# Second layer's attentions: two heads per transpose, and 112 keys contracted at once

**Trace summary.** How to read it: one execution, slowest core, us unless ns; L and a number is a source line. 1 busy time by engine, 2 the same in 40 slices (tenths; PEclk the granted TensorE clock), 3 DMA queues, 4 the chain that set the end, 5 groups by cost and what they waited for, 6 DMA issues and landing times. The chain is left out here.

```text
span 2772.3 us, 53063 instructions
## 1 busy us (share of the span) xinstructions
PE 2502.5 (90%) x16921; PEld 1671.0 (60%) x16921; DVE 1644.8 (59%) x2591; ACT 1231.4 (44%) x2433; POOL 1441.6 (52%) x1200
## 2 busy tenths in 40 slices
PE   5667999699999999999999998899888589999997
PEld 2444666355555555555555655777666478888886
DVE  4896777555566556656563323566455646666665
ACT  3442222355554555455454112344344256666654
POOL 0571565466676666666664000454255246566664
PEclk8566999799999999999999999999699689999998
DMA  1000100000000000000000200000000055555554
GB/s 45 0 0 14 34 26 20 28 16 21 24 18 18 21 23 18 18 21 23 18 18 14 69 0 2 1 0 0 1 1 0 10 149 164 156 166 149 163 164 132
DMA packets 97668, 122.43 MB, mean 44 GB/s; under 512 B 18481, under 2 KB 75405, under 8 KB 97614
## 3 DMA queue, kind: packets, MB, share of 16 engines
q1 hardware_dynamic: 97614, 121.71, 15.2%
HBM read 112.12 MB, written 2.08 MB: 41 GB/s over the span
## 5 line engine op out<-in xcount | busy, mean ns | idle before, releaser
L1091 ACT ACTIVATE b_pt<-ps 125x448 f32<-125x448 f32 x768 | 393.9, 547 | 407.3 <-PE ps L1683 386.8
L1366 POOL TENSOR_TENSOR b_sum<-b_pt 125x448 f32<-125x448 f32 x384 | 432.0, 1145 | 216.4 <-PE ps L1708 196.8
L730 DVE TENSOR_REDUCE b_mx<-ps 128x1 f32<-128x500 f32 x672 | 402.2, 671 | 161.0 <-PE ps L1667 161.0
L1699 PE MATMUL ps<-b_pt,b_kvr 125*64 125x448 f32 x1536 | 331.0, 551 | 12.4 <-ACT q_ctx L953 12.4
L1681 PE MATMUL ps<-q_all,b_khi 128*125 (+1 forms) x768 | 300.7, 392 | 3.6 <-DMA b_q<-b_mrow 2.4
L1465 POOL TENSOR_TENSOR e_gulo<-e_wgu,e_guhi 128x512 fp32r<-128x512 f32 x136 | 192.0, 1412 | 173.4 <-ACT e_guhi L953 171.6
L1683 PE MATMUL ps<-b_q,b_klo 128*125 128x448 f32 x768 | 281.4, 366 | 0.0
L1667 PE MATMUL ps<-b_khi,b_q 96*128 96x500 f32 x672 | 255.2, 430 | 5.4 <-DVE b_khi L725 5.4
L1958 PE MATMUL ps<-e_xhi,e_guhi 128*128 (+1 forms) x544 | 201.0, 370 | 10.4 <-issue 10.4
L722 DVE TENSOR_TENSOR b_klo<-ps,b_khi 64x375 fp32r<-64x375 f32 x128 | 69.9, 546 | 235.1 <-ACT b_khi L953 233.2
L1423 POOL TENSOR_TENSOR n_km<-n_kf,n_hm 128x448 f32<-128x448 f32 x128 | 115.7, 935 | 163.4 <-ACT n_kf L953 163.4
(11 more groups left out here) (265 smaller groups left out, 5015.8 us busy)
## 6 DMA issues: line engine op xcount, KB each, us to landing
e_wgu<-in_W_exp SPq DMA_DIRECT2D x136, 256.0 KB, 2.7
e_tw<-route_rows SPq DMA_DIRECT2D x136, 224.0 KB, 3.3
e_wd<-in_W_exp SPq DMA_DIRECT2D x136, 128.0 KB, 2.4
b_kv<-in_ctx SPq DMA_DIRECT2D x32, 375.0 KB
b_rrep<-b_rec SPq DMA_DIRECT2D x256, 28.0 KB, 1.8
a_wq<-in_Wq SPq DMA_DIRECT2D x16, 128.0 KB, 2.1
a_wo<-in_Wo_T SPq DMA_DIRECT2D x16, 128.0 KB, 2.1
x_tok<-in_x SPq DMA_DIRECT2D x1, 1792.0 KB, 10.0
```

The source lines that it names most:

```text
L730: v.tensor_reduce(b_mx3[:, j, k // 3, k % 3:k % 3 + 1], ps[:, k % 3, 0:4 * KP], AX.X, ALU.max).then_inc(b_mxd.sem, 1)
L1091: nc.scalar.activation(b_pt[:, c % 4, CHUNK * g:CHUNK * g + CHUNK], ps[0:KP, 3 + (2 * c + g) % 3, 0:CHUNK], ACT.Exp).then_inc(b_exp.sem, 1)
L1366: ins = p.tensor_tensor(b_sum[:, half], b_pt[:, 2 * u % 4, half], b_pt[:, 2 * u % 4 + 1, half], ALU.add)
L1699: ins = mm(ps[64 * g:64 * g + 64, 6, 0:CHUNK], b_kvr[:, c, :], b_pt[:, c % 4, CHUNK * g:CHUNK * g + CHUNK], start=c == 0, stop=c == KC - 1 ...
```

**Old kernel.**

| what | before |
|---|---|
| median of 3 runs | 2783.83 us (2778.21 to 2784.49) |
| profiled execution, its own time | 2774.22 us |
| its span in the profile | 2772.3 us |
| TensorE busy over the span | 2502.5 us (90%) |
| VectorE, ScalarE, GpSimd busy | 1644.8, 1231.4, 1441.6 us |
| self-attention: scores of three tiles in a row start at | 1852.78, 1867.68, 1882.58 us |
| cross-attention: scores of two tiles in a row start at | 2062.05, 2071.72 us |

**Reference program.**

```python
# self-attention (L1_attn): 16 heads of 16 features, two query sets on the same keys and values
q = concatenate([split(x @ Wq1), split(x @ Wq2)], axis=1)          # 32 heads
k2, v2 = repeat(split(x @ Wk), 2, axis=1), repeat(split(x @ Wv), 2, axis=1)
p = softmax(where(causal, q @ k2.T / 4, -big))
y1, y2 = split(p @ v2)
y = (y1 - sigmoid(x @ Wlam) * y2) ; out = y @ Wo
...
# cross-attention (L1_xattn): 16 heads of 16 features, keys and values from the context
p = softmax(where(causal, qh @ kh.T / 4, -big))
out = (p @ vh) @ Wout.T
```

**Change tried.** The probabilities of two neighbouring heads are now turned in one transpose of 112 x 112 in place of two of 112 x 56, so the two heads' keys lie on partitions 0 to 55 and 56 to 111. The values are made on 112 partitions: the tokens of a sequence stand twice in the stationary operand `n_xf` (GpSimd makes two copies in place of one), and on the way out of PSUM ScalarE multiplies them by a mask per partition, so that the first head's values are zero on the upper half and the second's on the lower. One matmul then contracts 112 keys of two heads and adds both heads' results into their 32 output rows. There are 4 groups of transposes in place of 8 in the self-attention, and 2 in place of 4 in the cross-attention. ScalarE copies the even groups and VectorE the odd ones (before, ScalarE copied groups 0, 1, 2, 4, 6 and VectorE 3, 5, 7; in the cross-attention 0, 1, 2 and 3). The second half of the next keys is issued after the last group, before after the fourth.

```diff
-    n_xf = sb("n_xf", [128, 2, KD, TILE])
+    n_xf = sb("n_xf", [128, 2, KD, 2, 2, S])
-    n_v = sb("n_v", [S, 2, 2, H, 2 * HD])
+    n_v = sb("n_v", [TILE, 2, 2, H // 2, 2 * HD])
+    n_own = sb("n_own", [TILE, 2])
-    n_pt = sb("n_pt", [S, 8, CHUNK])
+    n_pt = sb("n_pt", [TILE, 4, CHUNK])
...
-        return 8 * t if layer == 0 else 8 * NT + 4 * t
-    ACT_GROUPS = ((0, 1, 2, 4, 6), (0, 1, 2))
-    DVE_GROUPS = ((3, 5, 7), (3,))
+        return 4 * t if layer == 0 else 4 * NT + 2 * t
+    ACT_GROUPS = ((0, 2), (0,))
+    DVE_GROUPS = ((1, 3), (1,))
... VectorE
+        for e in range(2):
+            v.tensor_reduce(n_own[:, e:e + 1], ident[0:TILE, S * e:S * e + S], AX.X, ALU.add).then_inc(n_cst.sem, 1)
...
-                v.tensor_copy(n_pt[:, g, :], ps[0:S, 0, 0:CHUNK]).then_inc(n_td.sem, 1)
+                v.tensor_copy(n_pt[:, g, :], ps[0:TILE, 0, 0:CHUNK]).then_inc(n_td.sem, 1)
... ScalarE
-                ins = copy(vdst[:, :, :, e, HD * e:HD * e + HD], vsrc[:, :, :, e, :])
+                ins = nc.scalar.activation(vdst[:, :, :, e, :], vsrc[:, :, :, e, :], ACT.Identity, scale=n_own[:, e:e + 1])
...
-            copy(n_pt[:, g, :], ps[0:S, 2 - 2 * (g % 2), 0:CHUNK]).then_inc(n_te.sem, 1)
+            copy(n_pt[:, g, :], ps[0:TILE, 2 - 2 * (g % 2), 0:CHUNK]).then_inc(n_te.sem, 1)
...
-                if g == 2 and ahead == 2:
+                if g == ACT_GROUPS[layer][-1] and ahead == 2:
                     keys_lambda_out(base, t + 2, j, ns)
... GpSimd
-        p.memset(n_v[:], 0.0).then_inc(n_zero.sem, 1)
...
-                p.tensor_copy(n_xf[:, j, :, :], x_feat[:, :, bass.ds(TILE * t, TILE)]).then_inc(n_xfr.sem, 1)
+            for d in range(2):
+                    ins = p.tensor_copy(n_xf[:, j, :, :, d, :], x_feat[:, :, bass.ds(TILE * t, TILE)].rearrange("p k (e s) -> p k e s", e=2))
... TensorE, value_products
-                        ins = mm(ps[0:S, 2, D * e:D * e + D], n_xf[:, j, k, S * e:S * e + S], n_w[:, 3, k, :],
+                        ins = mm(ps[0:TILE, 2, D * e:D * e + D], n_xf[:, j, k, e, :, :].rearrange("p d s -> p (d s)"), n_w[:, 3, k, :],
... TensorE, attend
-            for g in range(4 * sets):
+            for g in range(2 * sets):
...
-                    ins = nc.tensor.transpose(ps[0:S, 2 - 2 * (g % 2), TILE * q:TILE * q + TILE],
-                                              n_e[:, j, S * (4 * g + q):S * (4 * g + q) + S], ident[0:TILE, 0:TILE])
+                    ins = nc.tensor.transpose(ps[0:TILE, 2 - 2 * (g % 2), TILE * q:TILE * q + TILE],
+                                              n_e[:, j, TILE * (4 * g + q):TILE * (4 * g + q) + TILE], ident[0:TILE, 0:TILE])
                 ins.then_inc(n_tr.sem, 1)
-                if g == 3 and ahead == 2:
+                if g == 2 * sets - 1 and ahead == 2:
                     key_products(base, t + 2, j, sets, 1)
...
-                    for o in range(2 * sets):
+                    for o in range(sets):
                         for r in range(4):
...
                             ins = mm(ps[32 * r:32 * r + 32, 1, 256 + TILE * col + S * e:256 + TILE * col + S * e + S],
-                                     n_v[:, j, e, head, :],
+                                     n_v[:, j, e, pair, :],
                                      n_pt[:, at // 4, TILE * (at % 4) + S * e:TILE * (at % 4) + S * e + S],
-                                     start=o == 0, stop=o == 2 * sets - 1)
+                                     start=o == 0, stop=o == sets - 1)
```

More of the change, by code:

```diff
@@ L1173, in vals @@
             act.wait_ge(n_pvm.sem, n_pvm.at(base + t - 1))
-            vsrc = ps[0:S, 2, :].rearrange("p (b g e d) -> p b g e d", b=2, g=H // 2, e=2)
-            vdst = n_v[:, j, :, :, :].rearrange("p b (g e) d -> p b g e d", e=2)
+            vsrc = ps[0:TILE, 2, :].rearrange("p (b g e d) -> p b g e d", b=2, g=H // 2, e=2)
+            vdst = n_v[:, j, :, :, :].rearrange("p b g (e d) -> p b g e d", e=2)
             for e in range(2):
-                ins = copy(vdst[:, :, :, e, HD * e:HD * e + HD], vsrc[:, :, :, e, :])
+                ins = nc.scalar.activation(vdst[:, :, :, e, :], vsrc[:, :, :, e, :], ACT.Identity, scale=n_own[:, e:e + 1])
             ins.then_inc(n_ve.sem, 1)
@@ L1201, in finish @@
             copy(n_yt[:, j, :, :], ps[:, 1, 256:256 + 2 * TILE].rearrange("p (k n) -> p k n", k=2)).then_inc(n_ye.sem, 1)
-        act.wait_ge(n_zero.sem, n_zero.at(3))
+        act.wait_ge(n_zero.sem, n_zero.at(2))
+        act.wait_ge(n_cst.sem, n_cst.at(4))
         for layer, ns in ((0, 2), (1, 1)):
@@ L1406, in _ @@
         p.memset(n_qz[:], 0.0).then_inc(n_zero.sem, 1)
-        pool.wait_ge(tail_used.sem, tail_used.at(2 * NT))
-        p.memset(n_v[:], 0.0).then_inc(n_zero.sem, 1)
         pool.wait_ge(w_ld[3].sem, w_ld[3].at(12 * 16))
@@ L1414, in stationary @@
             pool.wait_ge(n_vp.sem, n_vp.at(base + t - 1))
-            if ns == 2:
-                p.tensor_copy(n_xf[:, j, :, :], x_feat[:, :, bass.ds(TILE * t, TILE)]).then_inc(n_xfr.sem, 1)
-            else:
-                p.tensor_copy(n_xf[0:DC, j, 0, :], z_ctx[:, bass.ds(TILE * t, TILE)]).then_inc(n_xfr.sem, 1)
+            for d in range(2):
+                if ns == 2:
+                    ins = p.tensor_copy(n_xf[:, j, :, :, d, :], x_feat[:, :, bass.ds(TILE * t, TILE)].rearrange("p k (e s) -> p k e s", e=2))
+                else:
+                    ins = p.tensor_copy(n_xf[0:DC, j, 0, :, d, :], z_ctx[:, bass.ds(TILE * t, TILE)].rearrange("p (e s) -> p e s", e=2))
+            ins.then_inc(n_xfr.sem, 1)
             pool.wait_ge(n_ke.sem, n_ke.at(base + t + 1))
@@ L1809, in key_products @@
                 for k in range(KD):
-                    ins = mm(ps[0:TILE, 1, 2 * TILE:2 * TILE + H], n_xf[:, j, k, :], n_lam[:, k, :],
+                    ins = mm(ps[0:TILE, 1, 2 * TILE:2 * TILE + H], n_xf[:, j, k, :, :, :].rearrange("p e d s -> p (e d s)")[:, S:3 * S], n_lam[:, k, :],
                              start=k == 0, stop=k == KD - 1)
@@ L1826, in value_products @@
                     for k in range(KD):
-                        ins = mm(ps[0:S, 2, D * e:D * e + D], n_xf[:, j, k, S * e:S * e + S], n_w[:, 3, k, :],
+                        ins = mm(ps[0:TILE, 2, D * e:D * e + D], n_xf[:, j, k, e, :, :].rearrange("p d s -> p (d s)"), n_w[:, 3, k, :],
                                  start=k == 0, stop=k == KD - 1)
                 else:
-                    ins = mm(ps[0:S, 2, D * e:D * e + D], n_xf[0:DC, j, 0, S * e:S * e + S], z_wkv[:, D:2 * D],
+                    ins = mm(ps[0:TILE, 2, D * e:D * e + D], n_xf[0:DC, j, 0, e, :, :].rearrange("p d s -> p (d s)"), z_wkv[:, D:2 * D],
                              start=True, stop=True)
@@ L1887, in attend @@
                 for e in range(2):
-                    for o in range(2 * sets):
+                    for o in range(sets):
                         for r in range(4):
-                            at = 4 * sets * r + 2 * (2 * (o // 2) + col) + o % 2
-                            one = 8 * col + 2 * r + o % 2
-                            head = 8 * (o // 2) + one % 8 if sets == 2 else one
+                            at = 2 * sets * r + 2 * o + col
+                            pair = 4 * (o if sets == 2 else col) + r
                             ins = mm(ps[32 * r:32 * r + 32, 1, 256 + TILE * col + S * e:256 + TILE * col + S * e + S],
-                                     n_v[:, j, e, head, :],
+                                     n_v[:, j, e, pair, :],
                                      n_pt[:, at // 4, TILE * (at % 4) + S * e:TILE * (at % 4) + S * e + S],
-                                     start=o == 0, stop=o == 2 * sets - 1)
+                                     start=o == 0, stop=o == sets - 1)
             ins.then_inc(n_pvm.sem, 1)
@@ L1907, in _ @@
         pe.wait_ge(w_ld[3].sem, w_ld[3].at(12 * 16))
-        pe.wait_ge(n_zero.sem, n_zero.at(3))
-        pe.wait_ge(n_cst.sem, n_cst.at(2))
+        pe.wait_ge(n_zero.sem, n_zero.at(2))
+        pe.wait_ge(n_cst.sem, n_cst.at(4))
         for layer, ns in ((0, 2), (1, 1)):
```

**Effect.** The edit saved 1.7% of the run time.

| what | before | changed |
|---|---|---|
| median of 4 runs | 2781.44 us | 2735.18 us (2729.76 to 2739.41) |
| ratio, 95% interval | | 0.9831 (0.981 to 0.9851) |
| profiled execution, its own time | 2774.22 us | 2737.15 us |
| its span | 2772.3 us | 2735.4 us |
| TensorE busy over the span | 2502.5 us | 2458.7 us |

The kernel became faster by 46 us in the medians and by 36.9 us between the two profiled spans. The profiled execution of the kernel before (2774.22 us) was quicker than each of its four timed runs, so the profiles can place 36.9 us in stages, and the other 9 us can't be given to any. The starts of the score matmuls divide the stretch that the change touches. "Self-attention" runs from the scores of its second tile to those of its last, "between" from there to the first scores of the cross-attention, and "cross-attention" from its first scores to its last.

The account below looks back on a forecast made before the run. TensorE was taken to bound the self-attention, GpSimd's key spreading the cross-attention. 2783.8 - 23 - 19 gave about 2742 us, shaded for mis-sized copies or waits to 2744 us, range 2732 to 2762.

Parts of the forecast that it names:

- about 2.9 us of TensorE work would go: Self-attention, per tile: 16 fewer transposes save about 2.0 us, half of the 128 value matmuls 0.9 us.
- the last group of transposes would wait for VectorE: Self-attention: group 3 needs the bank of group 1, which VectorE copies after its subtractions; TensorE idles over 1 us.
- the loop over that copy: Self-attention: keys, ScalarE, GpSimd's spreading and next scores loop in about 13.3 us; 1.5 us a tile saved, about 23 us.
- the two groups ahead of the keys vanish: Cross-attention: groups 2 and 3 no longer precede the keys, removing 0.97 us and a wait of 0.34.
- GpSimd starts 1.3 us sooner: Cross-attention: GpSimd's 3.61 us of key spreading begin about 1.3 us earlier, and the scores with them.
- a tile takes 8.4 us: Cross-attention: tile length of 8.4 us after the change, from 9.67 us; about 19 us in all.
- the saved value matmuls add nothing: Cross-attention: the saved value matmuls lie beside the loop through GpSimd's key spreading and gain nothing.
- the sum of 42 us for the two stages: Whole kernel: about 23 us off in the self-attention and about 19 us off in the cross-attention.
- the 19 us of the cross-attention: Cross-attention: total saving expected from earlier keys and tiles of 8.4 us, about 19 us.
- the stretch between the attentions would hardly change: Transitions between the attentions: hardly any change expected, with no term in the sum.
- The way to slower: Cross-attention: TensorE activity near 80%, clock 0.50, tile work 14 us; 66 us more against 23 saved, about 2826 us.

**Why the prediction was right.**

**The sum.** Forecast were 2744 us; measured 2735.18, 9 us less and inside the range of 2732 to 2762. The gain has a different main cause in each attention. In the self-attention it is the work taken off TensorE, which set the length of a tile before (busy 14.18 of 14.90 us): 2.65 us of work went, and 1.66 us of it shortened the tile, because a new wait for VectorE took back the rest. In the cross-attention it is the earlier place of the keys: GpSimd, for which the scores wait, starts to spread them 1.27 us sooner, and the tile is 1.28 us shorter. Of the 36.9 us between the profiles the self-attention gave 21.7 us, the cross-attention 7.7 us and the stretch between them 7.7 us.

**The self-attention.** The prediction said that about 2.9 us of TensorE work would go, that the last group of transposes would wait for VectorE, which first subtracts the next tile's maxima and then copies the second group out, and that the loop over that copy, the keys and GpSimd's spreading of them would make a tile 13.3 us long in place of 14.90. Tiles at full clock took 13.24 us, and TensorE idled 1.10 us for VectorE's copy in each of them. Giving that one copy to ScalarE made the tile 12.12 us with the same TensorE work, which shows the wait. That tile is 2.78 us shorter than before, about the whole of the work that was removed. With VectorE's copy, putting work back beside the loop cost less than itself: 0.79 us of value matmuls lengthened the tile by 0.31 us, 1.36 us of transposes by 0.38 us. This does not make the removal needless: before, TensorE was busy 14.18 us of a tile, and no tile of 13.24 us could have held that. Nor was the loop through the keys shorter than before, for GpSimd started 9.53 us after a tile's scores in place of 8.33, but it was not the limit then. The work was somewhat mis-sized: 2.65 us went and not 2.9. The transposes of a tile fell from 4.03 us (1.05, 1.04, 0.93 and 1.01 us for eight each) to 2.21 us, since not every eight took 1.05 us before, and a group of four by itself takes 0.57 us and not half of that; the value matmuls fell by 0.79 us.

**The cross-attention.** The prediction said that the two groups ahead of the keys vanish, that GpSimd starts 1.3 us sooner, that a tile takes 8.4 us, and that the saved value matmuls add nothing. GpSimd started 1.27 us sooner, the tile took 8.36 us, and with the value matmuls issued twice it took 8.36 us again. The kernel before with nothing halved, but with the keys issued after the second of its four groups, took 8.58 us a tile against 9.64, so order alone gives five sixths of it (1.06 of 1.28 us). With every transpose of the changed kernel issued twice, which puts work back ahead of the keys, a tile took 9.13 us: there the removed transposes do count, because they stood in the loop.

**What did not come out as sized.** Several terms were off, in opposite directions. That the sum of 42 us for the two stages came close to the measured 46 us is partly luck. First, the 19 us of the cross-attention: in the profiled execution the stage gained 7.7 us, since several of its tiles ran in part at a lower granted clock. The same stage with the value matmuls issued twice, with the same tile at full clock, took 123.97 us against 134.05, 17.7 us less than before: so the profiled execution of the change lost some 10 us there. Second, four of the self-attention's tiles took 14.3 us for the same reason, about 1.1 us each; the interval between the second and third scores, 4.4 us shorter than before, made up for them and was not forecast by itself. Third, the prediction said that the stretch between the attentions would hardly change, and it became 7.7 us shorter. These windows of before and then of the changed kernel show it:

```profile
1957.08:2007.13 50.05, 40.08 (x457) 29.45 (x456) 19.62 (x46) 15.26 (x30) 10.24 (x8) 0.57 0.00 1
```
```profile
1936.45:1978.82 42.37, 30.71 (x297) 23.23 (x297) 18.33 (x44) 12.56 (x25) 10.68 (x10) 0.60 0.01 1
```

The last tiles of the self-attention fall into it, little overlaps with them, and the granted clock is mostly 0.50, so the same work takes about twice as long there: the 128 value matmuls of a tile took 3.21 us before, the 64 after took 1.72 us. TensorE was busy 9.4 us less in that stretch. That this is the reason for the 7.7 us is not shown. With the value matmuls issued twice TensorE was busy 3.0 us more there at about the same clock (0.59), and the stretch grew by 1.5 us to 43.87. With the transposes issued twice it took 42.49 us, as long as in the changed kernel, but its clock was higher (0.77). So the value matmuls account for about 1.5 us, as far as one profile of each kernel shows, and the cause of the rest stays open.

**The way to slower.** The prediction feared that the clock would be granted at 0.50 through the cross-attention and the time would end near 2826 us. It came in part: over the whole cross-attention the granted clock averaged 0.87, against 0.97 before. One tile there ran wholly at 0.50 (12.33 us) and five ran at 0.83 to 0.85, and that is where the 10 us went. The self-attention had short spells, too; in 2 us of it the clock was 0.50,

```profile
1864.00:1866.00 2.00, 2.00 (x66) 1.49 (x64) 1.08 (x1) 0.89 (x1) 2.00 (x4) 0.50 0.00 0
```

and the value matmuls in it took 1.72 us in place of 0.99.

**What to carry to other kernels.**

Before work is taken off an engine, ask what sets the length of a tile. Where that engine does, as in the self-attention here, removed work counts until another loop becomes the longest: 2.65 us went and 1.66 us came back. Where a helper does, as GpSimd with the keys in the cross-attention, work beside its loop counted for nothing, and an earlier place in the order gave most of the gain (1.06 of 1.28 us). When a change regroups copies between engines, look at what the new owner is doing at that moment: one copy given to an engine that was still busy with the next tile cost 1.1 us a tile, more than the 0.31 us that halving the value matmuls was worth there. The ends of a stage, where tiles don't overlap and the clock is low, belong into the sum as well: the stretch between the attentions became 7.7 us shorter, as much as the whole cross-attention gained, although its cause is shown only in part.

**What the runs showed of the hardware.**

TensorE's clock fell in short spells in stages where the kernel before kept it at 1.00 once past their first tiles. In the profile of the change, four of the 13 self-attention tiles after the first interval were about 1.1 us longer than the others (granted clock 0.88), and in the cross-attention three early and two late tiles took 9.7 to 10.0 us in place of 8.36 (0.83 to 0.85), beside one of 12.33 at its start (0.50; the kernel before took 11.08 us there, at 0.85). The kernel with the value matmuls issued twice does more and took the same time (2733.71 against 2735.18 us): its tiles were longer by 0.31 us in the self-attention, but only one tile was disturbed there (15.15 us), and only the first of the cross-attention, 9.92 us. In the kernel that took 12.12 us a tile no self-attention tile was disturbed. Ahead of the 0.50 in the window at 1864 TensorE had idled 0.20 and 1.10 us for copies, but so it had in undisturbed tiles. With one profile of each kernel, what decides which tile is hit stays open.

The clock also rose while TensorE did nothing but transposes. In the kernel with the transposes issued twice, this run of 32 stands in the stretch between the attentions, after 3.57 us of idle time:

```profile
1949.61 4.91 PE L1876 MATMUL ps<-ident,n_e 112*112 112x112 f32 x32 [3.57 <-POOL n_e L1435]
```

The granted clock was 0.50 from 1950.5 to 1952.5 us and 1.00 from 1953.5 us on, and a single transpose took 394 ns at the one and 259 ns at the other. The value matmuls behind it took 1.04 us in place of the 1.72 us of the changed kernel. A second run of 32 transposes in the same stretch, those of the tokens (`x_tok`) at 1960.86 us, took 7.05 us and stayed at 0.50, so what lets the clock rise stays open as well.

Contracting 112 partitions in place of 56 into 32 columns did not slow the matmuls: 128 took 1.78 us in the kernel before and again in the changed kernel with the value matmuls issued twice. They overlap as before, for 64 took 0.99 us while a single one lasts 213 ns (209 before). The Trainium skill, page "TensorE: Matmul & The Clock Gate", section "Part 3: Packing small matmuls — row/col tiling", says that matmuls of 32 output columns in distinct column groups run at the same time; the trace fits that, with starts about 12 ns apart (0.99 us less 213 ns, over 63), but no run here separates it from other ways of overlapping.

ScalarE's copies of the values grew from 371 to 470 ns each with the scale read from a column of SBUF. The Trainium skill, page "ScalarE: Activation LUTs", section "What ACT_TABLE_LOAD costs", gives about 93 ns for each such pointer operand; the trace's 99 ns agree, though the copies also moved from 56 to 112 partitions. ScalarE had idle time for it (busy 4.87 of the 13.28 us of a self-attention tile).
